# Four graph layers in one launch: the last gate of layer 0 beside layer 1's first tiles, and wider finishing steps in layer 2

**Profile.** How to read it: one execution, slowest core, us unless ns; L and a number is a source line. 1 busy time by engine, 2 the same in 40 slices (tenths; PEclk the granted TensorE clock), 3 DMA queues, 4 the chain that set the end, 5 groups by cost and what they waited for, 6 DMA issues and landing times. The chain is left out here.

```text
span 2448.1 us, 45783 instructions
## 1 busy us (share of the span) xinstructions
PE 2246.1 (92%) x17180; PEld 1704.3 (70%) x17180; DVE 1810.1 (74%) x2893; ACT 1372.0 (56%) x2132; POOL 111.5 (5%) x124
## 2 busy tenths in 40 slices
PE   5899999999999974999978899999699999999998
PEld 4677777867778653888867777777356666666667
DVE  6967879787787843111139999999598988998896
ACT  6655465564655634666645545555355655565556
POOL 2000000010010100000000000000000000000000
PEclk9899999999999986999999999999899999999999
DMA  7544141431411102222211221221211111111000
GB/s 175 108 61 55 42 78 44 78 58 55 78 43 45 35 35 78 86 87 80 88 49 48 73 64 61 68 70 59 74 44 35 44 48 35 44 52 48 27 31 27
DMA packets 63222, 147.77 MB, mean 60 GB/s; under 512 B 10055, under 2 KB 14810, under 8 KB 62045
## 3 DMA queue, kind: packets, MB, share of 16 engines
q1 hardware_dynamic: 56749, 111.62, 14.4%
q0 software_dynamic: 5760, 33.56, 8.3%
q10 hardware_dynamic: 560, 0.52, 0.1%
HBM read 170.82 MB, written 41.96 MB: 87 GB/s over the span
## 5 line engine op out<-in xcount | busy, mean ns | idle before, releaser
L1876 PE MATMUL bank<-VB,ph 128*128 128x257 f16 x2048 | 518.5, 278 | 74.5 <-ACT ph L1756 27.6
L1877 PE MATMUL bank<-VB,ph 128*128 128x257 f16 x2048 | 517.1, 277 | 0.0
L192 PE MATMUL bank<-s_row,kT_hi 128*128 128x512 f16 x1024 | 306.0, 381 | 8.2 <-DMA s_row<-qT_d 6.3
L1387 PE MATMUL bank<-VA,ph 128*128 128x257 f16 x1024 | 280.7, 274 | 7.1 <-DVE VA L1057 7.1
L1880 PE MATMUL bank<-VB,pl 128*128 128x257 f16 x1024 | 286.1, 279 | 0.0
L1876 PEld LDWEIGHTS bank<-VB,ph 128*128 128x128 f16 x2048 | 202.3, 99 | 117.3 <-ACT ag L1777 29.5
L2515 PE MATMUL bank<-VA,ph 128*128 128x257 f16 x1024 | 280.7, 274 | 3.0 <-ACT w_later_hi L2376 2.4
L2517 PE MATMUL bank<-VA,pl 128*128 128x257 f16 x1024 | 280.3, 274 | 0.0
L1389 PE MATMUL bank<-VA,pl 128*128 128x257 f16 x1024 | 280.3, 274 | 0.0
L1388 PE MATMUL bank<-VA,ph 128*128 128x257 f16 x1024 | 280.3, 274 | 0.0
L2516 PE MATMUL bank<-VA,ph 128*128 128x257 f16 x1024 | 280.3, 274 | 0.0
(11 more groups left out here) (333 smaller groups left out, 4596.4 us busy)
## 6 DMA issues: line engine op xcount, KB each, us to landing
mask<-mask_d SPq DMA_DIRECT2D x256, 256.0 KB, 2.7
mask_d<-in_adj POOLq DMA_DIRECT2D x8, 2048.0 KB, 23.3
xg<-x SPq DMA_DIRECT2D x16, 512.0 KB, 4.3
x<-xo POOLq DMA_DIRECT2D x16, 512.0 KB, 2.9
xg<-in_x SPq DMA_DIRECT2D x8, 512.0 KB, 12.9
w_d<-wr SPq DMA_DIRECT2D x8, 512.0 KB, 2.6
f<-w_d SPq DMA_DIRECT2D x8, 512.0 KB, 14.1
x<-xg SPq DMA_DIRECT2D x8, 512.0 KB, 3.9
```

The lines of the kernel that those rows point to most:

```text
L192: last = nc.tensor.matmul(out_ap, st, mv, start=(i == 0), stop=(i == len(todo) - 1))
L1387: nc.tensor.matmul(acc, ph[:, u % HR, c], v_row(V, 0, t), start=(t == 0), stop=False)
L1876: nc.tensor.matmul(acc, p_hi, v_at(V, 0, t), start=first, stop=False)
L1877: last = nc.tensor.matmul(acc, p_hi, v_at(V, 1, t), start=False, stop=final and not weighted)
```

**Timings so far.**

| what | us |
|---|---|
| median of 3 runs (2449.09 to 2451.63) | 2451.36 |
| the profiled execution: time / span | 2449.79 / 2448.1 |
| PE busy / DVE busy / ACT busy, whole span | 2246.1 / 1810.1 / 1372.0 |
| 880 to 960 us (end of layer 0, start of layer 1): PE busy / granted clock | 34.65 / 0.69 |
| 960 to 1240 us (layer 1): PE busy / DVE busy / ACT busy | 273.77 / 49.74 / 179.32 |
| 1300 to 1700 us (layer 2): PE busy / DVE busy / ACT busy | 363.25 / 367.14 / 202.51 |
| layer 2's minimum with 0 over 128x1024 on VectorE (L2172), one | 0.685 |
| a PE row `128x257` of a tile, mean as recorded | 0.274 to 0.280 |

**Computes.**

```python
def _L0_gnn_ref(h, adj, ...):                    # attention, then an enhancement and a gate
    Wh = h @ W
    e = leaky_relu(Wh @ a_src + (Wh @ a_dst).T, 0.2)
    h_attn = softmax(where(adj > 0, e, -9e15), axis=1) @ Wh
    ...                                          # h_enh and hs from Wh, row by row
    comb = concatenate([h_attn, hs], axis=1)
    g = sigmoid(silu(_ln(comb @ g1_w + g1_b, g_ln_g, g_ln_b)) @ g2_w + g2_b)
    return _ln(g * h_attn + (1.0 - g) * hs + h_enh, ln_g, ln_b)
def _L1_gnn_ref(x, adj, W, b):
    a = (adj == 1).astype(x.dtype)
    return (einsum('ij,jf->if', a, x) / sum(a, axis=1, keepdims=True)) @ W.T + b
def _L2_gnn_ref(x, adj, W, a):
    h = x @ W
    e = leaky_relu((h @ a[:D, 0])[:, None] + (h @ a[D:, 0])[None, :], 0.01)
    return elu(softmax(where(adj > 0, e, -1e12), axis=1) @ h)
def _L3_gnn_ref(X, A, Wq, Wk, Wv):
    S = (X @ Wq) @ (X @ Wk).T + mask
    return softmax(S, axis=1) @ (X @ Wv)
for layer in (L0, L1, L2, L3):                   # each on a normalized input, added to x
    x = x + layer(maximum(_layernorm(x), 0.0), adj, ...)
```

**Change tried.** After layer 0's main loop, the two trailing steps are written out in one straight order. Both halves of the last gate get their own PSUM banks (CD and AB). Between their steps PE runs the first 28 tiles of layer 1 for its first row group (ScalarE casts their masks), and layer 1 then begins with the last quad of that group. Three of the later weights and a vector are loaded during layer 0's end, into memory that dense weights have left. The product of Wq and Wk moves from layer 1's first group to the finish of its last one. Layer 0's last `fuse` reads its operand on the chip instead of from a round trip through memory.

In layer 2's finish, the minimum on VectorE becomes a Relu of the negated sums on ScalarE; the hi and lo parts of hT, qT and v become one operation each instead of 2, 2 and 4; and the reciprocals (`denominators`), `shift` and the lo parts of hT and qT stand between the p products and the pl parts of the next quad. The lo part of v stays after quad 7.

The diff, cut to its core:

```diff
         def v_column(V, part):
             return V[:, part * (T * VW):(part + 1) * (T * VW)].rearrange("p (t w) -> p t w", w=VW)[:, :, D]
 
+        dense_all = sb(top, "w_dense", [P, 2 * sizes[0]], F16)
+        later32 = dense_all[:, 2 * sizes[2]:4 * sizes[2]].bitcast(F32)
+        vecs = dense_all[:, 4 * sizes[2]:4 * sizes[2] + 4 * D].bitcast(F32)
+        s_later = sem("later_loaded")
+
+        def later(name):
+            _, at, k, n = where[name]
+            return later32[:, at:at + k * n].rearrange("p (k n) -> p k n", k=k)
+
         front = ExitStack()
...
+                    def load_later():
+                        sp.wait_ge(out_made.sem, out_made.upto(G - 1))
+                        for name, src in (("W2", "L2_gnn_W"), ("W1", "L1_gnn_WT"), ("Wv", "L3_gnn_Wv")):
+                            sp.dma_start(later(name)[:, :, 0:D], a[src].rearrange("(k p) n -> p k n", p=P)
+                                         ).then_inc(s_later, 16)
+                        sp.dma_start(vecs[:, :], a["L2_gnn_a"].partition_broadcast(P)).then_inc(s_later, 16)
 
...
+                    def next_masks(t0, t1):
+                        for t in range(t0, t1):
+                            u = G * T + t
+                            n = u // R
+                            act.wait_ge(s_mq[n % MS], 16 * (n // MS + 1))
+                            act.wait_ge(summed.sem, summed.upto(u - HR))
+                            nc.scalar.copy(ph[:, u % HR, :], mask[:, n % MS, (u % R) * GW:(u % R + 1) * GW]
+                                           ).then_inc(high.sem, 1)
+
+                    def last_cT_high(j):
+                        act.wait_ge(cT_made.sem, cT_made.upto(2 * (G - 1) + j))
+                        act.wait_ge(out_made.sem, out_made.upto(G - 1))
+                        k = K * (1 - j)
+                        nc.scalar.copy(cT[0][:, k:k + K, :], pair((CD, AB)[j])).then_inc(cT_hi.sem, 1)
...
+                    gate_tanh(G - 2, 1)
+                    keep_fe2(G - 1, 1)
+                    scale_rows(G - 1)
+                    next_masks(0, 4)
+                    last_cT_high(0)
+                    next_masks(4, 6)
+                    last_cT_high(1)
+                    next_masks(6, 13)
+                    last_gate_normal(0)
+                    last_gate_silu(0)
+                    last_gate_normal(1)
+                    last_sT_high(0)
+                    next_masks(13, 15)
+                    last_gate_silu(1)
+                    last_sT_high(1)
+                    next_masks(15, 17)
+                    last_gate_tanh(0)
+                    next_h(G - 2)
+                    V_high(G - 2)
+                    last_gate_tanh(1)
+                    next_masks(17, NEXT * R)
+                    next_h(G - 1)
+                    V_high(G - 1)
...
+                    fuse(G - 2)
+                    take_hs(G - 1)
+                    last_cT_low(0)
+                    last_cT_low(1)
+                    add_hs(G - 1)
+                    make_dl(G - 1)
+                    f_variance(G - 2)
+                    last_gate_variance(0)
+                    offset_x(G - 2)
+                    gate_shift(2 * G - 2)
+                    f_scale(G - 2)
+                    make_x(G - 2)
+                    last_gate_variance(1)
+                    x_variance(G - 2)
+                    gate_shift(2 * G - 1)
+                    last_sT_low(0)
+                    shift_of(xnb, xmv, xrs, G - 2, xrooted, h_made, xshifted)
+                    last_sT_low(1)
+                    gate_u(G - 1, 0)
+                    V_low(G - 2)
+                    gate_u(G - 1, 1)
+                    fuse(G - 1)
+                    f_variance(G - 1)
+                    f_scale(G - 1)
+                    offset_x(G - 1)
+                    make_x(G - 1)
+                    x_variance(G - 1)
+                    shift_of(xnb, xmv, xrs, G - 1, xrooted, h_made, xshifted)
+                    V_low(G - 1)
 
                 @block.tensor
                 def _(pe):
...
+                    def next_tiles(t0, t1):
+                        for t in range(t0, t1):
+                            u = G * T + t
+                            pe.wait_ge(high.sem, high.upto(u))
+                            if t % R == 0:
+                                pe.wait_ge(V_lo.sem, V_lo.upto(t // R))
+                            if t == 0:
+                                pe.wait_ge(scaled.sem, scaled.upto(G * R - 1))
+                            for i in range(R):
+                                acc = bank[i][:, 0:D + 1]
+                                c = slice(i * P, (i + 1) * P)
+                                nc.tensor.matmul(acc, ph[:, u % HR, c], v_own(VB, 0, t), start=(t == 0), stop=False)
+                                last = nc.tensor.matmul(acc, ph[:, u % HR, c], v_own(VB, 1, t), start=False, stop=False)
+                            last.then_inc(summed.sem, 1)
+
...
+                    def last_turn_c(j):
+                        if j == 0:
+                            pe.wait_ge(scaled.sem, scaled.upto(G * R - 1))
+                            pe.wait_ge(tanhed.sem, tanhed.upto(2 * (G - 2) + 1))
+                            pe.wait_ge(fe2_kept.sem, fe2_kept.upto(2 * G - 1))
+                        else:
+                            pe.wait_ge(hs_made.sem, hs_made.upto(G - 1))
+                        src = (ag, hsr)[j]
+                        for k in range(K):
+                            last = transposes(pe, bank[(CD, AB)[j] + k], lambda r: src[:, r * D + k * P:r * D + (k + 1) * P])
+                        last.then_inc(cT_made.sem, 1)
...
+                    project_out(G - 1, lambda: last_turn_c(0))
+                    next_tiles(0, 2)
+                    last_turn_c(1)
+                    next_tiles(2, 5)
+                    last_gate_one(0)
+                    last_gate_one(1)
+                    last_turn_gate(0)
+                    next_tiles(5, 9)
+                    last_turn_gate(1)
+                    next_tiles(9, 11)
+                    last_gate_two(0)
+                    next_tiles(11, 13)
+                    last_gate_two(1)
+                    next_tiles(13, NEXT * R)
 
...
+                skip = 0 if weighted else Q - 1
+                for x_ in () if weighted else (pe_q, act_q):
+                    x_.base -= skip * x_.per
...
-                    for q in range(Q):
+                def groups(eng, quad, part, make=None, between=None, beside=None):
+
+                    for q in range(skip, Q):
...
+                    for i in range(MS if skip else 0):
+                        sp.sem_inc(s_mask[i], 16 * len(range(i, skip, MS)))
+                    groups(sp, quad, work["sync"], None, work.get("sync_between"))
...
-                        if q == 0 and not isinstance(g, int) and sums_first:
-                            denominators(g - 1)
+                        if not isinstance(g, int):
...
+                    def middle(g, q):
+                        if q == 0:
+                            denominators(g)
+                        if "dve_middle" in work:
+                            work["dve_middle"](dve, g, q)
+
                     def part(dve, g, q):
-                        if q == 0 and (not sums_first or isinstance(g, int)):
-                            denominators(g)
+                        if isinstance(g, int) or not weighted:
+                            middle(g, q)
...
+            def sync_between():
+                for i, src in enumerate(("L3_gnn_Wq", "L3_gnn_Wk")):
+                    nc.sync.dma_start(qk32[:, i, :, :], a[src].rearrange("(k p) n -> p k n", p=P)).then_inc(s_later, 16)
+
+            def act_between():
+                nc.scalar.wait_ge(folded.sem, folded.upto(2 * K - 1))
+                nc.scalar.copy(w_later[0][:, 0:own], later32[:, 0:own]).then_inc(later_hi.sem, 1)
+
+            def dve_between():
+                nc.vector.wait_ge(s_later, 16 * 4)
+                for k in range(K):
+                    for j in range(2):
+                        nc.vector.tensor_tensor_reduce(
+                            out=junk[:, 2 * k + j, :], in0=later("W2")[:, k, 0:D], in1=vecs[:, j * D:(j + 1) * D],
+                            scale=1.0, scalar=0.0, op0=ALU.mult, op1=ALU.add,
+                            accum_out=later("W2")[:, k, D + 1 - j:D + 2 - j]).then_inc(folded.sem, 1)
+                nc.vector.wait_ge(later_hi.sem, later_hi.upto(0))
+                nc.vector.tensor_tensor(w_later[1][:, 0:own], later32[:, 0:own], w_later[0][:, 0:own], ALU.subtract
+                                        ).then_inc(later_lo.sem, 1)
...
-            act_s.plan(("ag", R), ("e", 1), ("h", R), ("hT", K), ("qT", K), ("v", R))
-            dve_s.plan(("rden", R), ("mn", 1), ("pos", 1), ("x", 1), ("xs", R), ("xm", R), ("xv", 1), ("nb", 1),
-                       ("hT", K), ("qT", K), ("v", R))
```

(93 more changed lines are left out.)

380 lines of the change are left out of this document (198 added, 182 removed).

**Predicted.** Bounds: a serial gate chain from 880 to 960 us, and PE and VectorE alternating in layer 2. About 36 us from the first part and 13 from layer 2, less 2 given back, made about 47: 2404 us, range 2389 to 2427.

**After the run.** New time over old: 0.9866, so faster.

The changed kernel takes 2417.66 us (median of 4 runs, 2416.89 to 2417.85) against 2451.0 us of the kernel before (median of 4 runs beside them); the ratio is 0.9866, with a 95% interval of 0.985 to 0.9882. That is 33.3 us less, inside the predicted range, but 13.7 us above the predicted 2404. The two parts of the change went opposite ways.

A forecast was written before the change was run, and what follows sets the result against it.

The forecast's parts named there:

- The 28 early tiles: Layer 0's end: 224 layer 1 matmuls, 25.6 us of PE work, fit into the 45 us that PE idles in the chain.
- The chain of gate steps: Layer 0's end, 880 to 960 us: the serial chain itself shortens by about 5 us.
- The strongest way to a slower kernel: Queued casts and tiles stretch the chain by their saving, unpipelined v stalls VectorE 2 us a group: about 2463 us; slower 0.03.
- The boundary between the layers: Layer 0's last VectorE step to layer 1's first cast: some 4 us less, with the weights loaded earlier.
- the move of the Wq-Wk product: Into layer 1's idle tail: perhaps 2 us gained.
- gain 2 us in each of seven groups: Layer 2: net 2 us a group, 13 us in all, then PE's own work is the floor.
- VectorE's waits for qT: Layer 2: VectorE loses these waits, 9.0 us.
- The joined v: Layer 2: v's lo part waits about 1.5 us a group longer, for all four products and one wide cast.
- the wait for the root: Layer 2: VectorE loses this wait, 8.0 us.
- the minimum: Layer 2: VectorE loses this operation, seven of 0.685 us.
- The reciprocals ahead of the pl parts: Layer 2: with the reciprocals before the pl parts, the wait for ag (14.1 us before) shrinks.
- The last group's finish: End of layer 2: no longer pipelined, it gives back 2 us.

**Why the total was right and one half of the sum wrong.**

The main cause of the measured 33 us is the part in layers 0 and 1: with layer 2's finish left as it was, the kernel took 2407.94 us, some 42 us below the kernel before (2450.1 beside it). Layer 2's part took about 10 of them back.

- **The 28 early tiles were forecast at 25.6 us of TensorE work moved into idle time.** This held. From layer 1's first mask cast to its first reciprocals (the start of the division by its first group's sums) it is 6.5 us with the tiles run early and 31.6 in the changed kernel without them, so 25.1 us. Without them the whole kernel took 2443.46 us, 25.8 more. That this comes so near to 25.6 is partly chance, since the 25.8 also hold what the tiles did for the chain's clock.
- **The chain of gate steps was forecast to shorten by about 5 us.** The mechanism was right and the size was too small. The chain ended at 933.8 us instead of 944.7. Without the tiles it ended at 937.5, so the rest of the change (the new order, the two halves in banks of their own, an operand read on the chip; not separated) is worth 7.2 us. The other 3.7 come with the tiles: the granted clock over 880 to 934 us was 0.98 with them and 0.76 without. The strongest way to a slower kernel, that casts and tiles queued ahead of the chain's steps stretch it, did not come about.
- **The boundary between the layers was forecast at 4 us, the move of the Wq-Wk product at 2.** From the start of layer 0's last VectorE step to layer 1's first cast it is 5.7 us instead of 11.3. From that cast to the first reciprocals the gain, beyond the tiles' 25.6, is about 2 us (34.0 less 6.5 less 25.6). But layer 1's tail, where the product now runs, gives back as much: 27.8 instead of 26.5 us from its last reciprocals to layer 2's first weight product, and with layer 2's finish as before 87.9 instead of 85.4 us to layer 2's first reciprocals. So no net gain of the product is seen; it was not tried by itself.
- **Layer 2 was forecast to gain 2 us in each of seven groups. This step failed in its sign**: from layer 1's last reciprocals to layer 2's last it was 479.8 us, and 473.9 with layer 2's finish as before. Two things were wrong in it.
  - The sum counted VectorE's waits for qT as time won. They did not go (10.9 us, where they were 9.0), and they were not on the path: from quad 2 to the end of a group TensorE sets the pace without a gap (35.8 of 35.8 us busy in one group). So VectorE, freed of other work, only runs into the next wait: it waits 33.4 us for v where it waited 8.5. This wait did not cost the time either. With v narrow again it was 13.1 us shorter, and the kernel took 2417.71 us, the same; with the reciprocals alone put back behind the pl parts it was as long (33.1 us), and the kernel was 14.5 us faster. The joined v, forecast to cost 1.5 us a group, cost nothing in this order. The other two terms, the wait for the root (8.0 us) and the minimum (seven of 0.685), stand ahead of quad 2's pl. In the order with the reciprocals put back, layer 2's other steps do bring 8.5 us (465.4 instead of 473.9); no run shows how these divide.
  - The reciprocals ahead of the pl parts were counted as a gain, since TensorE's wait for ag (the finished group's sums divided by their denominators, made by ScalarE, which frees the sums' banks) shrinks. It did shrink, from 14.1 to 1.2 us, and TensorE waited longer for pl, 36.0 instead of 19.0. Two waits a group, of 2.0 and 2.7 us on average, had become a wait of 4.1 us in the middle of the group, at the entry of the stretch where TensorE has no slack, beside one of 1.2 at its start. Behind the long one the first matmuls ran at about half clock (0.53 for 3.6 us in one group). In the kernel before, the slow stretch stood at the start of most groups, where TensorE has to wait for the next pl anyway; a group that had it at quad 2 took 57.5 us, one that had it at the start 54.7. With the reciprocals alone put back the kernel took 2403.16 us, 14.5 less; there a group with a slow stretch at its start took 54.23 us and one at full clock throughout 54.20. With 30 matmuls of no use in the long wait, and nothing else changed, it took 2403.16 us as well, and the seven intervals between layer 2's reciprocals fell by 15.0 us, from 393.2 to 378.2. So the half clock at this place is what turns layer 2's part up to its last reciprocals from a gain of about 9 us (473.9 to 464.8) into a loss of 6 (473.9 to 479.8).
- **The last group's finish was forecast to lose 2 us.** From layer 2's last reciprocals to the end it is 731.0 us instead of 728.1.

In layer 2 the sum was off by some 21 us: a gain of 13 less 2 was forecast, and about 10 were lost. The first part made up about 6 of them, with 42 us instead of 36. The total fell in the range because of this, which was luck, and because the range reached 23 us beyond the forecast on the slow side.

The Trainium skill, "TensorE: Matmul & The Clock Gate", section "HAM oscillation — how this bites in real kernels", describes a loop whose TensorE waits for a load in each turn and therefore starts each turn cold. The trace agrees, here with a wait for VectorE: each of the seven groups paid, 1.6 us in one and 2.8 in the next.

The Trainium skill, "VectorE: DVE Perf Modes", section "The TRN2 errata — SBUF-src ops pay a fixed extra latency per instruction", says that a latency of on-chip memory (SBUF) shows between instructions, so that one large tile pays it once and many small ones each time. The trace agrees on the busy time: v's lo part, which reads one operand from SBUF and one from PSUM, takes 1.23 us in one operation and took 1.70 in four (0.424 each). The runs show that this bought nothing in the order of the changed kernel (2417.66 us against 2417.71 with v in four).

**What to carry to other kernels.**

Work that depends on nothing late belongs in the gaps of a serial chain. Here it did not lengthen the chain, whose engines had idle time (TensorE was busy 29.5 of 54 us without it), and on TensorE it also gave the chain a higher clock, 0.98 instead of 0.76. Before a wait is counted as gain, follow the loop that closes around it: on an engine that runs ahead of the one that sets the pace, removing a wait only moves it. And where TensorE waits counts as much as how long: look at the granted clock behind each wait, and ask whether the stretch that follows has slack.

**What the runs showed that was not expected.**

The order of reciprocals and subtractions, four operations of 0.15 us each moved by 2.5 us, was worth 14.5 us. The early order by itself cost nothing: with matmuls of no use holding the clock up, it took 464.8 us from layer 1's last reciprocals to layer 2's last, against 465.4 with the reciprocals put back. The cost of one such wait also alternated from group to group, 1.6 and 2.8 us, with the same 4.1 us of wait before it: 18 matmuls at half clock in the one case and 27 in the other. What sets this was not tried. At the start of a group the slow stretch cost nothing that could be measured (54.23 us with it, 54.20 without). And the tiles put into layer 0's chain made the chain 3.7 us shorter.
